# Routing weights of 13 expert chunks loaded by broadcasting DMAs instead of spread by matmuls

## The chip, the cores and the metric

One Trainium2 chip; the program runs on all 8 cores, each on its own quarter of one of the two batches (cores 0 to 3 and 4 to 7), with no exchange between cores. The metric is the device time of the slowest core in microseconds (us). Each core has TensorE (PE, matmuls), VectorE (DVE), ScalarE (ACT), GpSimd (POOL) and SyncE (SP, which here only issues DMAs), each with an instruction queue of its own that it works through in order; they wait for each other on semaphores.

## The reference

A block of three layers on x of 2 x 1024 x 128, in float32:

```
x = x + 0.5 * ffn(layernorm(x))
x = x + attention(layernorm(x))        # 16 heads of 8, ALiBi bias
x = x + 0.5 * ffn(layernorm(x))

def ffn(x):                            # 16 experts of width 64, 2 of them chosen for each token
    logits = sigmoid(x @ gate_w + gate_b)
    values, indices = top_k(logits, 2);  values /= sum(values)
    all = silu(x @ experts_wg) * (x @ experts_wu) @ experts_wd     # every expert, every token
    return x + shared_mlp(x) + sum(values * all[indices])
```

## The kernel before

Each core computes the first feed-forward block for all 1024 tokens of its batch (its keys and values need them), attention for its own 256 tokens as queries, and the second feed-forward block for these 256.

The first block (`ffn1`) works on two slabs of 512 tokens. A slab has nine chunks of the hidden dimension: chunk 0 is the shared expert (64 rows), chunks 1 to 8 hold two experts each (128 rows). The chunks are numbered on through both slabs, n = 0 to 17; n = 0 and n = 9 are the shared ones. The hidden dimension lies on the partitions and the 512 tokens on the columns. Float32 products are made of three fp32r matmuls each, on a high and a low part of both operands. For chunk n:

- `gate_up` (L1112): six PE matmuls into two PSUM banks (gate, up);
- `silu_of` (L693): ACT; `gated_of` (L906): DVE, silu times up, into `gated`, two buffers;
- `weights` (L1152): one PE matmul of a 0/1 matrix (`select`, with entries 0.5) with the routing weights turned to rows (`wT`: 16 experts in three bf16 parts) writes the weight of every token, spread over the 64 partitions of its expert, to the one bank `wt_ps`. Since there is one bank, it waits for the product of the chunk before;
- `hidden_of` (L923): DVE, `gated` in SBUF times that bank, into `hidden`. "Hidden n" below;
- `hidden_high` (L700) rounds it on ACT ("high n"), and `split_hidden` (L421) subtracts on POOL ("low n"), SBUF to SBUF;
- `down` (L1168): three PE matmuls, summed over a slab in `out_ps`; the third needs low n.

`chunks` sets PE's order. In step n it issues `gate_up(n + 2)`, `weights(n + 1)`, what `beside(n)` names, and `down(n - 2)`; at a slab's first step `down` of two chunks. ACT's loop issues `silu_of(n + 1)` and then `hidden_high(n)`. DVE issues gated n, hidden n. POOL issues low n and, between these, small jobs: after low 4 the weights of slab 1 are split into three bf16 parts (`split_weights`, five instructions), after low 5 the query weights are scaled (L606, L607), after low 6 to 9 `q_heads` is set to zero (L613).

Hidden n may be written when low n-3 is done (three buffers), and high n when `down(n - 4)` is done.

The routing of a slab runs on DVE (`route`, L883 to L896), ahead of the chunks for slab 0 and after hidden 3 for slab 1. Its result goes through `split_weights` on POOL, `turn_weights` on PE (L1106, four transposes) and `weights_out` on ACT (L680). For slab 1 these two stand in step 6.

After slab 0: `sum_out` (L707, ACT), `turn_sum` (L1181, PE, in step 11), `update` (L939) and moments (L852, L858) on DVE, `inverse_deviation` and `minus_mean` on POOL (L487 to L497, ahead of low 12), `normalise` on ACT (L670), `turn` on PE (L1087, step 14), and from there keys, query and, after the last chunks, attention. `turn_query` (L1235) needs the query's split (L508, L511) by POOL, which stands between low 15 and low 16.

SP's queue issues all loads at the start, two loads of `decay`, and then from 59 us on the loads of `raw_rows`.

Of the kernel before, what the change touches and what calls it, by code (L numbers as in the profile page):

```python
# [175 lines left out]

def chunk_of(e, ns):

    return e // NCH * N + e % NCH + 1
# [23 lines left out]
def build_program(nc, d, x_in, x_out):  # L203
    with ExitStack() as ctx:
# [69 lines left out]

        raw_gu = probs_all[:, 0:GU]
# [39 lines left out]
        gate_high_s, gate_low_s = sem("route_high"), sem("route_low")  # L315
        v_zeros_s, v_more_zeros_s, v_ones_s = sem("v_zeros"), sem("v_more_zeros"), sem("v_ones")
# [99 lines left out]

        def split_hidden(eng, F, n, done):

            rows = rows_of(n % N)
            eng.wait_ge(F.high_s, n + 1)  # L420
            eng.tensor_tensor(hid_parts[1][n % RING][rows, 0:F.width], hid[n % HID][rows, 0:F.width],  # L421
                              hid_parts[0][n % RING][rows, 0:F.width].bitcast(F32), ALU.subtract).then_inc(done, 1)

        with nc.Block() as block:
# [3 lines left out]
            def _(sp):  # L428
                def load_decay(g):
# [52 lines left out]
            def _(pool):  # L482
# [112 lines left out]
                for n in range(NS * N - 1):  # L595
# [14 lines left out]
                    if n == 4:  # L610
                        split_weights(pool, ffn1, 1)
# [45 lines left out]
            def _(act):  # L657
# [19 lines left out]
                def weights_out(F, s):  # L677
# [3 lines left out]
                                   aux_ps[0:3 * E].bitcast(BF16)[:, F.cols[s]], ACT.Copy).then_inc(F.wt_s, 1)  # L681

# [99 lines left out]
                weights_out(ffn1, 0)  # L782
                for n in range(NS * N):
                    if 2 <= n < NS * N - 1:
                        silu_of(ffn1, n + 1)
                    if n == 6:
                        weights_out(ffn1, 1)
# [55 lines left out]
            def _(dve):  # L843
# [65 lines left out]
                def hidden_of(F, n):  # L909
# [11 lines left out]
                    dve.wait_ge(F.gated_s, e + 1)  # L921
                    dve.wait_ge(F.w_s, e + 1)
# [160 lines left out]
            def _(pe):  # L1083
# [25 lines left out]

                def product(F, out, at, s):  # L1110
# [29 lines left out]
                def weights(F, n):  # L1140
                    s, c = divmod(n, N)
                    e = n - s - 1
                    if c == 0:
# [11 lines left out]
                def down(F, n):  # L1155
# [4 lines left out]
                    if n < 2:  # L1160
                        pe.wait_ge(low_s, n + 2)
                    pe.wait_ge(F.high_s, n + 1)
# [84 lines left out]
                def before(n):  # L1247
# [3 lines left out]
                    if n == 14:  # L1251
                        pe.wait_ge(ffn1.wt_s, NS)
                        turn(norm2[0])

                def beside(n):

                    if n == 6:
                        turn_weights(ffn1, 1)
# [196 lines left out]
def build(nc, shapes):  # L1455

    d = {key: nc.dram_tensor(name, shape, dt, kind="ExternalInput").ap() for key, name, shape, dt in shapes}
    out = nc.dram_tensor("out_0_dram", (OWN, C), F32, kind="ExternalOutput").ap()
    tiled = "(n p) c -> p n c"
    build_program(nc, d, d["x"].rearrange(tiled, p=P), out.rearrange(tiled, p=P))  # L1460
# [20 lines left out]
```

## Time and profile before

| | us |
|---|---|
| three runs | 167.1, 167.57, 169.08 (median 167.57) |
| profiled execution, its own time | 167.59 |
| span of its slowest core (core 6), first to last instruction | 165.5 |
| spans of the eight cores | 163.8 to 165.5 |
| PE busy | 143.0 (86%) |
| DVE, ACT, POOL busy | 104.8, 89.4, 91.5 |

The profile is one execution of the slowest core. Of the 167.59 us, 2.1 lie outside the span. Over the whole span PE has the largest share, and the chain of waits (the work that ended last, followed back step by step to what released it) has 61% of its time on PE. The stage that the change touches lies between 23 us (first `weights` matmul) and 67 us (last `down` of slab 1). TensorE's granted clock is 1.00 in it, that is 2.4 GHz.

### The profile page before, as it was taken

Reading aid. Unit: us, or ns where it says so; the run is one execution under the profiler, and the core shown is the slowest. Engines: PE = TensorE matmul, PEld = TensorE weight load, DVE = VectorE, ACT = ScalarE, POOL = GpSimd, SP = SyncE. Lnnn points to the kernel's source line nnn. Section 1 sums busy time; section 2 is a strip of 40 time slices with the busy share of each in tenths; the row PEclk is TensorE's granted clock in tenths of the full one; section 3 lists DMA queues with packets and bytes.
Section 4 is the critical chain, followed back from the end, with each engine's and each line's share of the span. In section 5 each row is a group of like instructions: output and inputs, shape, how many; then the busy total and the mean of one; then the engine's idle time right before and its main releaser. Section 6 shows DMA issues by size and latency. Waiting matters only on the chain.

```text
span 165.5 us, 2734 instructions; the slowest of 8 cores (163.8 to 165.5 us)
## 1 busy us (share of the span) xinstructions
PE 143.0 (86%) x851; PEld 92.3 (56%) x851; DVE 104.8 (63%) x290; ACT 89.4 (54%) x187; POOL 91.5 (55%) x151
## 2 busy tenths in 40 slices
PE   3967979899999999997989869698989697888981
PEld 1325856576776668655456536354644343658870
DVE  4187868996559466698756757666768111338861
ACT  4035636156564755766955455556666676404740
POOL 8464599389999559528745676733241500020860
PEclk9999999999999999999999999999999999999999
DMA  4899920000000025621203030000000000000001
GB/s 123 218 278 312 306 67 2 4 0 2 0 2 0 4 63 127 152 73 30 63 5 95 0 95 0 0 4 2 0 4 0 0 2 4 0 0 0 4 0 32
DMA packets 6413, 8.57 MB, mean 52 GB/s; under 512 B 800, under 2 KB 4320, under 8 KB 6272
## 3 DMA queue, kind: packets, MB, share of 16 engines
q1 hardware_dynamic: 6400, 8.41, 18.5%
q8 instruction: 7, 0.11, 0.3%
q14 instruction: 6, 0.05, 0.1%
HBM read 5.92 MB, written 0.13 MB: 37 GB/s over the span
## 4 chain that ended last, share of the span: by engine, by line
PE 61%; DVE 11%; ACT 10%; POOL 7%; DMA 4%; issue 4%; SPq 1%; POOLq 1%; DVEq 0%; ACTq 0%
PE psum L1112 15%; PE psum L1344 10%; PE psum L1168 8%; PE psum L1285 6%; PE psum L1324 5%; DMA x<-in_x_dram 4%; ACT probs L754 4%; PE psum L1152 3%; DVE top L969 3%; PE psum L1187 2%; PE psum L1356 2%; PE psum L1297 2%; POOL probs L556 2%; PE psum L1087 1%; DVE x_n L864 1%
## 5 line engine op out<-in xcount | busy, mean ns | idle before, releaser
L754 ACT ACTIVATE probs<-psum 128x512 f32<-128x512 f32 x64 | 35.1, 604 | 18.8 <-PE psum L1324 12.4
L421 POOL TENSOR_TENSOR hidden_low<-hidden,hidden_high 128x512 fp32r<-128x512 f32 (+3 forms) x25 | 28.3, 1135 | 15.8 <-ACT hidden_high L700 15.6
L969 DVE TENSOR_REDUCE top<-psum 128x1 f32<-128x512 f32 x32 | 20.7, 684 | 10.1 <-PE psum L1285 10.1
L1285 PE MATMUL psum<-k_rows,q_heads 128*128 128x512 f32 x64 | 25.7, 415 | 0.0
L976 DVE CUSTOM_DVE_ANT_0 silu<-psum,decay 128x512 f32<-128x512 f32 x32 | 20.3, 685 | 6.4 <-PE psum L1285 6.4
L700 ACT ACTIVATE hidden_high<-hidden 128x512 fp32r<-128x512 f32 (+3 forms) x27 | 15.0, 557 | 13.1 <-DVE hidden L923 13.1
L923 DVE TENSOR_TENSOR hidden<-gated,psum 128x512 f32<-128x512 f32 (+1 forms) x24 | 14.2, 597 | 9.4 <-PE psum L1152 8.7
L1112 PE MATMUL psum<-xT_high,w_gate_up_high 128*128 128x512 f32 (+1 forms) x51 | 19.7, 386 | 0.5 <-DVE gated L906 0.5
L1324 PE MATMUL psum<-q_heads,k_rows 128*128 128x512 f32 x48 | 19.6, 439 | 0.5 <-ACT probs L754 0.3
L525 POOL CAST q_heads<-q_turned 32x256 fp32r<-32x256 f32 x36 | 14.1, 393 | 8.0 <-ACT q_turned L747 6.3
L1112 PE MATMUL psum<-xT_low,w_gate_up_high 128*128 128x512 f32 (+1 forms) x51 | 18.2, 358 | 0.0
L1112 PE MATMUL psum<-xT_high,w_gate_up_low 128*128 128x512 f32 (+1 forms) x51 | 18.2, 357 | 0.0
L1344 PE MATMUL psum<-probs,v 128*32 128x256 f32 x256 | 16.9, 385 | 0.0
L906 DVE TENSOR_TENSOR gated<-silu,psum 128x512 f32<-128x512 f32 (+1 forms) x24 | 14.1, 593 | 2.5 <-ACT silu L693 1.6
L693 ACT ACTIVATE silu<-psum 128x512 f32<-128x512 f32 (+3 forms) x27 | 13.9, 514 | 2.8 <-PE psum L1112 2.8
L1285 PEld LDWEIGHTS psum<-k_rows,q_heads 128*128 128x128 f32 x64 | 11.9, 188 | 5.6 <-issue 2.8
L556 POOL TENSOR_TENSOR probs<-probs,decay_exp 128x512 f32<-128x512 f32 x8 | 10.2, 1277 | 5.6 <-ACT probs L754 5.6
L1324 PEld LDWEIGHTS psum<-q_heads,k_rows 128*128 128x128 f32 x48 | 8.8, 188 | 6.9 <-ACT probs L754 3.9
L1168 PE MATMUL psum<-hidden_high,w_down_high 128*128 128x512 f32 (+3 forms) x27 | 12.3, 457 | 0.0
L1112 PEld LDWEIGHTS psum<-xT_high,w_gate_up_high 128*128 128x128 f32 x51 | 9.7, 190 | 2.9 <-DVE gated L906 1.0
L1192 PE MATMUL psum<-wT 128*128 128x512 bf16 x28 | 9.1, 487 | 2.6 <-DVE wT L1005 2.6
L1344 PEld LDWEIGHTS psum<-probs,v 128*32 128x32 f32 x256 | 6.8, 109 | 6.7 <-issue 2.2
(136 smaller groups left out, 256.4 us busy)
## 6 DMA issues: line engine op xcount, KB each, us to landing
decay_exp<-in_decay_exp_dram SPq DMA_DIRECT2D x1, 1024.0 KB, 12.5
decay<-in_decay_dram SPq DMA_DIRECT2D x4, 256.0 KB, 3.9
raw_rows<-keys_high SPq DMA_DIRECT2D x8, 128.0 KB, 2.6
probs<-in_gate_up_dram SPq DMA_DIRECT2D x1, 640.0 KB, 8.2
x<-in_x_dram SPq DMA_DIRECT2D x2, 256.0 KB, 4.7
probs<-in_down_dram SPq DMA_DIRECT2D x1, 512.0 KB, 6.5
q_all<-in_q_all_dram SPq DMA_DIRECT2D x1, 512.0 KB, 9.6
raw_rows<-keys_low SPq DMA_DIRECT2D x4, 128.0 KB, 2.6
```

The costliest lines, as they stand in the source:

```text
L421: eng.tensor_tensor(hid_parts[1][n % RING][rows, 0:F.width], hid[n % HID][rows, 0:F.width], hid_parts[0][n % RING][rows, 0:F.width].bitcas ...
L525: pool.tensor_copy(q_heads[rows, g, j], q_turned[rows, g]).then_inc(done, 1)
L700: act.activation(hid_parts[0][n % RING][rows, 0:F.width], hid[n % HID][rows, 0:F.width], ACT.Copy).then_inc(F.high_s, 1)
L754: act.activation(probs[:, w % SLOTS, 2 * pair:2 * pair + 2], score_of(u).rearrange("p (j t) -> p j t", j=2), ACT.Exp).then_inc(exp_s, 1)
L923: dve.tensor_tensor(to, gated[e % 2][:, 0:F.width], weights_of(F, e), ALU.mult).then_inc(F.hid_s, 1)
L969: dve.tensor_reduce(top[:, b:b + 1], tile_of(b), AX_X, ALU.max).then_inc(tile_free_s, 1)
L976: dve.tensor_tensor_reduce(junk[:, b % 2], tile_of(b), table, 1.0, -3.0e38, ALU.add, ALU.max, top[:, b:b + 1]).then_inc(tile_free_s, 1)
L1112: ins = pe.matmul(out, w_gu[a][:, at:at + P], xT[b][:, F.cols[s]], start=(k == 0), stop=(k == 2))
L1168: ins = pe.matmul(out_ps[:, 0:F.width], w_dn[a][rows, at:at + C], hid_parts[b][n % RING][rows, 0:F.width], start=(c == 0 and k == 0), stop ...
L1285: pe.matmul(tile_of(b), q_heads[:, g, j, i * P:(i + 1) * P], k_rows[:, g, at:at + SLAB], start=True, stop=True).then_inc(tile_s, 1)
L1324: ins = pe.matmul(score_of(u), k_rows[:, g, at:at + P], q_heads[:, g, heads].rearrange("p j t -> p (j t)"), start=True, stop=True)
L1344: ins = pe.matmul(acc_ps[j * JW:(j + 1) * JW], v_tiles[:, p * TPS + s, at:at + JW], probs[:, w % SLOTS, j], start=(s == 0), stop=(s == TPS ...
```

## The change

For 13 chunks (slab 0: chunks 4 to 8, that is n = 4 to 8; slab 1: chunks 1 to 8, n = 10 to 17) the `weights` matmul is left out and DVE multiplies `gated` with a buffer in SBUF, `spread_all`, that SP's queue has loaded. The three first expert chunks of slab 0 keep the matmul. For this

- PE turns the weights of a slab, unsplit float32, into 16 rows (`turn_route_rows`, four transposes; slab 0 in step 0 beside what was there, slab 1 in step 5 in place of `turn_weights` in step 6);
- ACT copies the 16 rows to SBUF, halved (`route_rows_out`; slab 0 ahead of high 0, slab 1 between silu 6 and high 5, in place of `weights_out` ahead of high 6);
- SP stores them to DRAM (32 KB), waits for that, and loads each row to 64 partitions, in six groups of chunks (`SPREAD`), two DMAs each, one for each half of the partitions: 1.31 MB for slab 0 (0.52 for chunks 4 and 5, 0.79 for 6 to 8), 2.10 MB for slab 1;
- POOL's `split_weights` of slab 1 becomes one instruction, `scale_weights`.

`spread_all` lies where the raw weights lay, and has room for eight chunks; the last two groups wait for the chunks of slab 0 whose place they take.

```diff
+SPREAD = ((0, 4, 5), (0, 6, 8), (1, 1, 1), (1, 2, 3), (1, 4, 6), (1, 7, 8))
+def spread_slot(c):
+    return (c - SPREAD[0][1]) % NCH
...
+        def scale_weights(eng, F, s):
+            t = F.tiles[s]
+            eng.wait_ge(F.chosen_s, s + 1)
+            scale = inv[:, t].unsqueeze(2).to_broadcast([P, F.tps, E])
+            eng.tensor_tensor(sig[:, t, 0:E], wts[:, t], scale, ALU.mult).then_inc(F.parts_s, 1)
...
+                def store_route_rows(s):
+                    sp.wait_ge(rows_turned_s, s + 1)
+                    sp.dma_start(route_rows[s], turned_rows[s]).then_inc(rows_stored_s, 16)
+                    sp.wait_ge(rows_stored_s, 16 * (s + 1))
+
+                def spread(k):
+                    s, lo, hi = SPREAD[k]
+                    at, many = spread_slot(lo), hi - lo + 1
+                    rows = route_rows[s].rearrange("(c h) t -> h c t", h=2)
+                    for half in range(2):
+                        sp.dma_start(spread_all[half * I:(half + 1) * I, at:at + many],
+                                     rows[half, lo - 1:hi].unsqueeze(0).to_broadcast([I, many, SLAB])
+                                     ).then_inc(spread_s[k], 16)
...
+                store_route_rows(0)
+                sp.wait_ge(low_s, len(PIECES) - 1)
+                sp.wait_ge(last_low_s, 1)
+                spread(0)
+                spread(1)
                 sp.wait_ge(zeros_s, 4)
                 for g in range(DECAYS):
                     load_decay(g)
+                store_route_rows(1)
+                spread(2)
+                spread(3)
+                for k in (4, 5):
+                    sp.wait_ge(ffn1.hid_s, SPREAD[k][2] + 1)
+                    spread(k)
...
                     if n == 4:
-                        split_weights(pool, ffn1, 1)
+                        scale_weights(pool, ffn1, 1)
...
+                def route_rows_out(s):
+                    act.wait_ge(rows_ps_s, s + 1)
+                    act.activation(turned_rows[s], (out_ps, aux_ps)[s][0:E], ACT.Copy, scale=0.5).then_inc(rows_turned_s, 1)
...
                 weights_out(ffn1, 0)
+                route_rows_out(0)
...
-                    if n == 6:
-                        weights_out(ffn1, 1)
+                    if n == 5:
+                        route_rows_out(1)
...
                     dve.wait_ge(F.gated_s, e + 1)
+                    if F is ffn1 and spread_of(s, c) is not None:
+                        dve.wait_ge(spread_s[spread_of(s, c)], 32)
+                        dve.tensor_tensor(to, gated[e % 2], spread_all[:, spread_slot(c)], ALU.mult).then_inc(F.hid_s, 1)
+                        return
                     dve.wait_ge(F.w_s, e + 1)
...
+                def turn_route_rows(s):
+                    pe.wait_ge(ffn1.parts_s, s + 1)
+                    if s > 0:
+                        pe.wait_ge(ffn1.wt_s, 1)
+                    to = (out_ps, aux_ps)[s]
+                    for k, n in enumerate(tiles_of(s)):
+                        ins = pe.transpose(to[0:E, k * P:(k + 1) * P], sig[:, n, 0:E], ident)
+                    ins.then_inc(rows_ps_s, 1)
...
-                    if c == 0:
+                    if c == 0 or (F is ffn1 and spread_of(s, c) is not None):
                         return
...
                 def beside(n):
-                    if n == 6:
-                        turn_weights(ffn1, 1)
+                    if n == 0:
+                        turn_route_rows(0)
+                    if n == 5:
+                        turn_route_rows(1)
```

Where instructions come to stand. PE's queue around the turning of slab 1's weights; L1112 is gate and up, L1152 the weights, L1106 the turning, L1168 down. Before, in steps 5 and 6 (from the last matmul of up 8 on):

```order
L1112 MATMUL psum<-xT_low,w_gate_up_high 128x512
L1152 MATMUL psum<-wT,select 128x512
L1106 MATMUL psum<-identity_bf,wts_parts 48x128 x4
L1168 MATMUL psum<-hidden_high,w_down_high 128x512
L1168 MATMUL psum<-hidden_high,w_down_low 128x512
L1168 MATMUL psum<-hidden_low,w_down_high 128x512
```

Now, from the last matmul of up 7 on (L1180 gate and up, L1175 the turning, L1238 down):

```order
L1180 MATMUL psum<-xT_low,w_gate_up_high 128x512
L1175 MATMUL psum<-early,sigmoid 16x128 x4
L1238 MATMUL psum<-hidden_high,w_down_high 128x512
L1238 MATMUL psum<-hidden_high,w_down_low 128x512
L1238 MATMUL psum<-hidden_low,w_down_high 128x512
L1180 MATMUL psum<-xT_high,w_gate_up_high 128x512
```

The weights matmul is gone, and the turning, with its wait for POOL, stands one step earlier: ahead of `down(3)` and `gate_up(8)`.

ACT's queue at the same place, before, from silu 6 on (L693 silu, L700 high, L680 the copy of the turned weights):

```order
L693 ACTIVATE silu<-psum 128x512
L700 ACTIVATE hidden_high<-hidden 128x512
L693 ACTIVATE silu<-psum 128x512
L680 ACTIVATE wT<-psum 48x512
L700 ACTIVATE hidden_high<-hidden 128x512
```

Now, from silu 6 on (L747 silu, L754 high, L735 the copy):

```order
L747 ACTIVATE silu<-psum 128x512
L735 ACTIVATE q_turned<-psum 16x512
L754 ACTIVATE hidden_high<-hidden 128x512
L747 ACTIVATE silu<-psum 128x512
L754 ACTIVATE hidden_high<-hidden 128x512
```

The copy stands ahead of high 5 and silu 7, where it stood ahead of high 6 and silu 8.

SP's queue between the last load of the start and the first `raw_rows`, now:

```order
L502 DMA decay_exp<-in_decay_exp_dram 128x2048
L456 DMA route_rows_dram<-q_turned 16x512
L464 DMA probs<-route_rows_dram 64x2x512 x2
L464 DMA probs<-route_rows_dram 64x3x512 x2
L471 DMA decay<-in_decay_dram 128x4x128 x2
L456 DMA route_rows_dram<-q_turned 16x512
L464 DMA probs<-route_rows_dram 64x512 x2
L464 DMA probs<-route_rows_dram 64x2x512 x2
L464 DMA probs<-route_rows_dram 64x3x512 x2
L464 DMA probs<-route_rows_dram 64x2x512 x2
```

Before, only the row with `decay` (there L432) stood between these; `probs` is the tensor in which `spread_all` lies.

## Rows read from the trace of the kernel before

**Rows 1.** Head of the profile page.

```profile
span 165.5 us, 2734 instructions; the slowest of 8 cores (163.8 to 165.5 us)
```

**Rows 2.** Chain of waits, 20 to 80 us: start us, us, engine and line.

```profile
31.48 0.69 DVE gated L906
...
35.51 0.23 PE psum L1152
...
46.08 1.40 PE psum L1112 x6
...
47.71 0.44 PE psum L1181 x4
...
55.58 0.44 PE psum L1087 x4
...
61.43 0.70 DVE hidden L923
...
62.56 1.41 PE psum L1168 x6
63.97 0.87 PE psum L1235 x8
```

**Rows 3.** Timeline of POOL: start us, us, engine, line, operation [idle before <-releaser].

```profile
24.92 3.79 POOL L421 TENSOR_TENSOR hidden_low<-hidden,hidden_high 64x512 fp32r<-64x512 f32 x3
29.10 1.28 POOL L421 TENSOR_TENSOR hidden_low<-hidden,hidden_high 128x512 fp32r<-128x512 f32 x1 [0.39 <-ACT hidden_high L700]
33.74 1.30 POOL L421 TENSOR_TENSOR hidden_low<-hidden,hidden_high 128x512 fp32r<-128x512 f32 x1 [3.36 <-ACT hidden_high L700]
...
35.16 0.57 POOL L409 TENSOR_TENSOR wts_parts<-wts,inv 128x64 bf16<-128x64 f32 x1
...
36.99 1.73 POOL L421 TENSOR_TENSOR hidden_low<-hidden,hidden_high 128x512 fp32r<-128x512 f32 x1
...
41.05 0.96 POOL L613 MEMSET q_heads<- 128x1024 f32 x1
...
44.11 1.29 POOL L421 TENSOR_TENSOR hidden_low<-hidden,hidden_high 128x512 fp32r<-128x512 f32 x1
...
51.01 0.23 POOL L487 TENSOR_SCALAR var_eps<-mean_var 128x4 f32<-128x4 f32 x1
...
62.27 0.87 POOL L511 TENSOR_TENSOR q_all<-q_full,q_all 128x256 f32<-128x256 f32 x1
```

**Rows 4.** Timeline of DVE, same columns.

```profile
29.25 1.16 DVE L889 COPY two<-top 128x8 f32<-128x8 f32 x1
...
32.25 0.69 DVE L923 TENSOR_TENSOR hidden<-gated,psum 128x512 f32<-128x512 f32 x1
...
34.23 1.36 DVE L932 SCALAR_TENSOR_TENSOR x<-x_n,x 128x512 f32<-128x512 f32 x1
...
64.25 0.69 DVE L421 TENSOR_TENSOR hidden_low<-hidden,hidden_high 128x512 fp32r<-128x512 f32 x1 [0.76 <-ACT hidden_high L700]
```

**Rows 5.** Timeline of ACT, same columns.

```profile
23.21 0.59 ACT L680 ACTIVATE wT<-psum 48x512 bf16<-48x512 bf16 x1 [2.07 <-PE psum L1106]
...
53.00 1.65 ACT L670 ACTIVATE x_n<-x,minus_mean_rstd,rstd 128x128 f32<-128x128 f32 x4
```

**Rows 6.** DMA issues: transfer, KB each, median us from issue to landing.

```profile
decay<-in_decay_dram SPq DMA_DIRECT2D x4, 256.0 KB, 3.9
raw_rows<-keys_high SPq DMA_DIRECT2D x8, 128.0 KB, 2.6
...
raw_rows<-keys_high SPq DMA_DIRECT2D x8, 64.0 KB, 2.1
...
out_dram<-x SPq DMA_DIRECT2D x1, 128.0 KB, 2.1
```

**Rows 7.** Stretches: busy us of the engines, TensorE clock, DMA share, GB/s.

```profile
61.00:62.00 1.00, 0.98 (x5) 0.48 (x3) 0.57 (x1) 0.00 (x0) 1.00 (x2) 1.00 0.77 199
```

**Rows 8.** Timeline of SP's queue, issue of two DMAs.

```profile
59.26 1.33 SPq L440 DMA_DIRECT2D raw_rows<-keys_high  x2
```

More of the change, by code:

```diff
@@ L174, in columns, with spread_of @@
     return views
+SPREAD = ((0, 4, 5), (0, 6, 8), (1, 1, 1), (1, 2, 3), (1, 4, 6), (1, 7, 8))
+def spread_of(s, c):
+    return next((k for k, (slab, lo, hi) in enumerate(SPREAD) if slab == s and lo <= c <= hi), None)
+def spread_slot(c):
+    return (c - SPREAD[0][1]) % NCH
 def chunk_of(e, ns):
@@ L200, with build_program @@
 LAST = NS * NG
-def build_program(nc, d, x_in, x_out):
+def build_program(nc, d, x_in, x_out, route_rows):
     with ExitStack() as ctx:
@@ L273, in build_program @@
         yT = out_sb[:, OWN:2 * OWN]
+        spread_all = probs_all[:, 0:NCH * SLAB].rearrange("p (c t) -> p c t", c=NCH)
+        turned_rows = [q_turned.rearrange("p g t -> p (g t)")[0:E, s * SLAB:(s + 1) * SLAB] for s in range(NS)]
         raw_gu = probs_all[:, 0:GU]
@@ L315, in build_program @@
         gate_high_s, gate_low_s = sem("route_high"), sem("route_low")
+        rows_ps_s, rows_turned_s, rows_stored_s = sem("route_rows_psum"), sem("route_rows_turned"), sem("route_rows_stored")
+        spread_s = [sem(f"route_spread_{k}") for k in range(len(SPREAD))]
         v_zeros_s, v_more_zeros_s, v_ones_s = sem("v_zeros"), sem("v_more_zeros"), sem("v_ones")
@@ L1161, in down @@
                         pe.wait_ge(low_s, n + 2)
+                    if F is ffn1 and n == 0:
+                        pe.wait_ge(rows_turned_s, 1)
                     pe.wait_ge(F.high_s, n + 1)
@@ L1251, in before @@
                     if n == 14:
-                        pe.wait_ge(ffn1.wt_s, NS)
+                        pe.wait_ge(rows_turned_s, NS)
                         turn(norm2[0])
                 def beside(n):
-                    if n == 6:
-                        turn_weights(ffn1, 1)
+                    if n == 0:
+                        turn_route_rows(0)
+                    if n == 5:
+                        turn_route_rows(1)
                     if n == 14:
@@ L1458, in build @@
     out = nc.dram_tensor("out_0_dram", (OWN, C), F32, kind="ExternalOutput").ap()
+    route_rows = nc.dram_tensor("route_rows_dram", (NS, E, SLAB), F32, kind="Internal").ap()
     tiled = "(n p) c -> p n c"
-    build_program(nc, d, d["x"].rearrange(tiled, p=P), out.rearrange(tiled, p=P))
+    build_program(nc, d, d["x"].rearrange(tiled, p=P), out.rearrange(tiled, p=P), route_rows)
 def kernel(**inputs):
```

## The prediction, made before the changed kernel ran

> **What bounds the kernel.** I read the chain of waits first. Its span is 165.5 us [rows 1], and between 33 and 61 us it is PE throughout: gate and up, down, and between them a weights matmul at 0.23 each [rows 2]. So the 13 removed matmuls lie on the path, and what they free looks like 13 x 0.23 = 3.0 us. The chain leaves PE at two places in the stage: up to 31.48, where gated 4 waits for DVE's routing of slab 1, and at 61.43, where the last weights matmul waits for hidden 16 [rows 2]. Then I read the timelines of the three other engines, since a PE that gets shorter is caught up by the next one. POOL is the narrow one: low 8 ends at 44.11 + 1.29 = 45.40 and the last down of slab 0 that needs it ends at 46.08 [rows 2, 3]. Its third matmul starts 0.4 before that end, so POOL is 0.3 ahead there, no more.
>
> The same timelines show a second thing. DVE's L932, which reads two operands in SBUF, takes 1.36, from 34.23 to 35.59 [rows 4]; POOL's low 4, which also reads SBUF, runs to 33.74 + 1.30 = 35.04 [rows 3]. POOL's L409 then ends at 35.73, just after L932. DVE's copy L889 ends at 30.41, 0.03 behind low 3 (29.10 + 1.28). Low 5 takes 1.73 in place of 1.29. Each stands still until the other engine's instruction is over. The hidden product of before takes 0.69 beside low, with one operand in PSUM [rows 4]. The changed one has both in SBUF: 13 instructions join those that exclude POOL's.
>
> **The start of slab 0.** New on the path: four fp32 transposes on PE, 0.44 (as L1181) [rows 2], and ACT's copy of 16 x 512, which I price as L680, 0.59 [rows 5]. The copy stands ahead of high 0 and waits for the transposes, which follow the first weights matmul. L680 ends at 23.80, the transposes at about 24.65, the copy at 25.3, high 0 at 25.9; low 0 starts at 25.9 for 24.92, one us later. POOL's idle 0.39 ahead of low 3 takes up a part: low 3 ends at 31.0 for 30.38 [rows 3]. L889 ends with it, so gated 4 starts at 32.1 for 31.48: **+0.6**. The weights matmul of chunk 4 lies in the same stall and saves nothing.
>
> **The loads.** The rows are in SBUF at 25.3. The store is priced by the store of the output, 2.1 [rows 6], though it is 32 KB and not 128: 27.5. A DMA takes SP about 0.65 to issue [rows 8], so data flow from about 28.6. As rate I take 199 GB/s, what the queue moved with transfers back to back [rows 7]; the slow end is 67, a 256 KB load charged with its whole 3.9 [rows 6]; between them lies 131, the 64 KB more that cost 0.5 [rows 6]. At 199 the first group (0.52 MB) lands at 28.6 + 2.6 + 0.7 = 31.9 and the second (1.31 MB in all) at 28.6 + 6.6 + 0.7 = 35.9. I take the fast end because these loads too are issued back to back from one queue. The loads of `decay` behind them are wanted only by attention.
>
> **Hidden 4 to the turning.** Hidden 4 starts at 32.9, one us after its load. Hidden 5 follows at 34.24, when low 4 wants to start (34.36, 0.6 later than before). Low 4 waits for it, to 34.9, and ends at 36.2. L932, ready at 34.8, waits for low 4 and ends 0.55 later, at 36.75. `scale_weights`, behind low 4 on POOL, waits for L932: 36.9. PE has ended up 7 at 35.51 + 0.6 - 0.23 = 35.9 and stands at the turning, which is one step earlier than before: idle 1.0, then 0.44, to 37.35. With down 3, gate and up 8 and down 4 (0.7 + 1.4 + 0.7) PE is at 40.15, for 39.3 before: **+0.8**, although three matmuls are gone. Behind PE's turning, ACT's copy ends at 38.05, high 5 at 38.6, and low 5 starts at 38.7 for 36.99 [rows 3].
>
> **POOL to the end of slab 0.** From the start of low 5 to the end of low 8 POOL has 45.40 - 36.99 - 0.45 = 7.96 of own work, without a gap: four lows, the query weights, two memsets of 0.96 [rows 3]. So low 8 ends at 46.7 if no hidden product stands in its way and at 48.1 if 7 and 8 both do, at 0.69 each. I take one: 47.4, and the last down of slab 0 ends at 47.7 for 46.08 [rows 2]: **+1.6**. The four instructions that `scale_weights` saves on POOL, 1.5 us, are used up by the later start.
>
> **Slab 1.** POOL needs 5.5 from low 8 to low 11, so `inverse_deviation` starts at 53.0 for 51.01 [rows 3], and ACT normalises from 55.0 to 56.65 for 53.00 to 54.65 [rows 5]. PE alone would be at `turn` at 47.7 + 9.5 - 4 x 0.23 = 56.3, for 55.58. It ends it at 56.9 for 56.02: +0.9. From there to the end of down 15 it took 7.95. Three more weights matmuls and the wait for hidden 16 go: 0.23, and 0.81 where the stretch from 61.05 to 62.56 shrinks to the 0.70 of down 13 [rows 2]. That gives 63.8 for 63.97: -0.2. But `turn_query` follows, which needs the query's split on POOL: it ended at 63.14 [rows 3], keys are 0.7 later, and one collision puts it at 64.5, +0.7. I take the middle, **+0.3**, and after `turn_query` (L1235) [rows 2] nothing is changed. Against the profiled execution's own 167.59 this is 167.9; the median of the runs is 167.57, the same within 0.1. The forecast's own range is -0.5 (no collision after hidden 5) to +2.5 (the other seven products of slab 1 each take something from POOL, which has to do low 9 to 12 without gaps), 167.1 to 170.1.
>
> **Rules weighed.** The row first: a DVE product of 512 with both operands in SBUF takes 0.69, and one with PSUM 0.69 too [rows 4], so I let the duration stand. The Trainium skill (VectorE: DVE Perf Modes, The TRN2 errata) gives 58 cycles of fixed cost from SBUF and 120 from PSUM; by it hidden 4 and 5 would be 0.13 shorter together and the sum 167.8. The exclusion is shown by L932, L409 and low 5 above. The Trainium skill (SBUF — State Buffer, Who interferes with whom) says that a VectorE instruction with two SBUF inputs and a GpSimd one that reads SBUF hold one port in turn, and that a GpSimd write alone is free of it; by that rule, the trace agrees, and the memsets are where a hidden product costs nothing.
>
> **Rival A, the ports don't matter (faster).** Hidden products and lows fall beside each other, or this operation doesn't exclude POOL. For it: in slab 1 the products no longer wait for PE and can start any time. Against it: L932. Then `scale_weights` ends at 36.05, low 5 starts at 37.8, low 8 ends at 45.8, the last down of slab 0 at 46.1; `turn` ends at 55.4, and the query's split lies 1.4 earlier: 166.1. If also nothing but PE counted, 3.0 less 0.44 for the new transposes, 165.0.
>
> **Rival B, the loads are late (slower).** Sixteen engines read the same few 2 KB rows over and over, a pattern for which the trace has no row. Hidden 6 wants the second group at 37.4. It is late below 1.31 MB / (37.4 - 28.6 - 0.7 us) = 160 GB/s, inside my bounds. At 131 it comes at 39.3, and half of that passes on, 168.9. At 100 it comes at 42.4, five us late, and the 2.1 MB of slab 1 keep the queue busy to 63, behind their products too; hidden 6 holds DVE, high 6, low 6 and PE: +4.5, 172.4. At 67 it would be past 180. The Trainium skill (DMA: Bandwidth & Descriptors, Latency and other measured facts) has loads in lockstep at a large power-of-two pitch fall to 103 GB/s, by aliasing of HBM channels as it infers; if reading one row 64 times is like that, B's 172.4 is the time. No run here shows it.
>
> **Rival C, nothing moves.** The weights matmuls sat in time that PE waits for anyway: 167.6. Against it: rows 2, where 12 of 13 stand in an unbroken chain.
>
> **Numbers.** Forecast 0.52, A 0.24, B 0.19, C 0.05. The predicted time is 167.9. The range 165.9 to 171.2 leaves out the faster third of A (0.08) and the larger part of B (0.12). Over 2% (3.4 us, about what a measurement of this kernel tells from no change) faster: 0.02. Slower: 0.15, nearly all from B. Within: 0.83.
>
> **What would show it.** Right: PE idle about 1 us ahead of L1175 at 36, released by POOL; hidden rows of 0.8 to 1.9 beside lows, and lows of 1.5 to 2; low 8 ending 1 to 3 us later than 45.40; PE waiting for low in the downs of slab 0. Wrong: all hidden rows at 0.69 (A); DVE waiting for `route_rows_dram` ahead of hidden 4, 6, 11 or 13 (B). I would also be wrong if DVE, held up by POOL, gated PE's up products in slab 1, which I have priced at nothing since gated stands two chunks ahead.

## The result and the profile after

| | before | changed |
|---|---|---|
| median, us (4 runs each) | 167.52 | 171.81 (171.03 to 172.91) |
| ratio, 95% interval | | 1.0243 (1.0157 to 1.0329) |
| again, beside the variants | 168.24 (29 runs) | 172.42 (6 runs), 1.0237 (1.0186 to 1.0287) |
| span of the slowest core | 165.5 | 169.7 |
| spans of the eight cores | 163.8 to 165.5 | 164.5 to 169.7 |

The change costs 2.4%, about 4 us. Some executions of every kernel are some per cent longer, with cores at a lower granted clock; the ratios, and the times of the experiments, leave these out, before and changed alike, and of one variant (no loads) one run is left.

The page after (core 7) with the span, the busy shares and the chain's shares; the span answers to [rows 1]:

```profile
span 169.7 us, 2726 instructions; the slowest of 8 cores (164.5 to 169.7 us)
PE 143.7 (85%) x842; PEld 94.1 (55%) x842; DVE 105.4 (62%) x290; ACT 89.7 (53%) x188; POOL 93.0 (55%) x147
...
PE 43%; POOL 22%; ACT 11%; issue 6%; DMA 6%; DVE 6%; SPq 3%; POOLq 1%; ACTq 0%; DVEq 0%
```

PE had 61% of the chain; now 43%, and POOL has 22%. But this page is of one core, and cores differ by 5 us (core 7 also began the stage at the lower of the two clock levels, 1.2 GHz: 0.50 from 24 to 28 us). So I compare each core with itself, by two stretches: from its first weights matmul to `turn_query` ("the stage"), and from there to the projection after attention ("attention"). The group of each line gives its first start. Core 3 before, then after (columns: line, count, shortest/median/longest ns, first and last start):

```profile
L1152 PE MATMUL psum<-wT,select x24: 272/391/393, 22.8 to 157.6; 96*128 96x512 bf16 x16, 96*128 96x256 bf16 x8
L1235 PE MATMUL psum<-early,q_all x8: 272/272/273, 62.8 to 63.5; 128*128 128x128 f32 x8
```

```profile
L1220 PE MATMUL psum<-wT,select x11: 273/284/392, 21.0 to 157.9; 96*128 96x256 bf16 x8, 96*128 96x512 bf16 x3
L1305 PE MATMUL psum<-early,q_all x8: 272/273/328, 62.6 to 63.4; 128*128 128x128 f32 x8
```

The stage takes 62.8 - 22.8 = 40.0 before and 62.6 - 21.0 = 41.6 after. Core 3 is the plain case: its loads come in time and its clock is 1.00 between 20 and 66 us. On the eight cores the median is 39.9 before, 42.2 after (41.5 to 42.9). Attention takes 79.1 before and 79.6 after on seven cores, 81.1 on core 7.

**Where PE stands.** What PE waited for on core 3 after, between 20 and 66 us (us in total, times, longest):

```profile
PE psum L1180 <- DVE gated L961: 1.6, 1, 1.6
...
PE psum L1238 <- POOL hidden_low L446: 1.1, 1, 1.1
PE psum L1175 <- POOL sigmoid L440: 0.9, 1, 0.9
```

Before, in the same stage of core 3, the first was 0.5 and the other two were not there:

```profile
PE psum L1112 <- DVE gated L906: 0.5, 1, 0.5
```

POOL, DVE and ACT of core 3 after (start us, us, engine, line, operation [idle before <- releaser]; answers to [rows 3, 4, 5]):

```profile
23.05 5.01 POOL L446 TENSOR_TENSOR hidden_low<-hidden,hidden_high 64x512 fp32r<-64x512 f32 x4 [0.95 <-ACT hidden_high L754]
32.10 1.72 POOL L446 TENSOR_TENSOR hidden_low<-hidden,hidden_high 128x512 fp32r<-128x512 f32 x1 [4.04 <-ACT hidden_high L754]
...
33.95 0.57 POOL L440 TENSOR_TENSOR sigmoid<-wts,inv 128x64 f32<-128x64 f32 x1
...
39.20 1.65 POOL L446 TENSOR_TENSOR hidden_low<-hidden,hidden_high 128x512 fp32r<-128x512 f32 x1
...
43.85 1.26 POOL L446 TENSOR_TENSOR hidden_low<-hidden,hidden_high 128x512 fp32r<-128x512 f32 x1
...
61.70 0.86 POOL L561 TENSOR_TENSOR q_all<-q_full,q_all 128x256 f32<-128x256 f32 x1
```

```profile
25.84 2.28 DVE L938 TENSOR_SCALAR sigmoid<-wts 128x64 f32<-128x64 f32 x1
...
29.83 0.68 DVE L961 TENSOR_TENSOR gated<-silu,psum 128x512 f32<-128x512 f32 x1
...
32.59 1.78 DVE L991 SCALAR_TENSOR_TENSOR x<-x_n,x 128x512 f32<-128x512 f32 x1
...
53.27 1.55 DVE L979 TENSOR_TENSOR hidden<-gated,probs 128x512 f32<-128x512 f32 x1
```

```profile
21.86 0.59 ACT L735 ACTIVATE q_turned<-psum 16x512 f32<-16x512 f32 x1 [0.92 <-PE psum L1175]
...
35.22 0.59 ACT L735 ACTIVATE q_turned<-psum 16x512 f32<-16x512 f32 x1 [2.71 <-PE psum L1175]
```

The same core before, POOL and then DVE:

```profile
23.91 3.79 POOL L421 TENSOR_TENSOR hidden_low<-hidden,hidden_high 64x512 fp32r<-64x512 f32 x3
28.06 1.29 POOL L421 TENSOR_TENSOR hidden_low<-hidden,hidden_high 128x512 fp32r<-128x512 f32 x1 [0.36 <-ACT hidden_high L700]
...
43.08 1.27 POOL L421 TENSOR_TENSOR hidden_low<-hidden,hidden_high 128x512 fp32r<-128x512 f32 x1
...
61.23 0.88 POOL L511 TENSOR_TENSOR q_all<-q_full,q_all 128x256 f32<-128x256 f32 x1
```

```profile
24.96 0.69 DVE L923 TENSOR_TENSOR hidden<-gated,psum 128x512 f32<-128x512 f32 x1 [0.34 <-PE psum L1152]
...
27.23 0.52 DVE L883 TENSOR_SCALAR sigmoid<-wts 128x64 f32<-128x64 f32 x1
...
30.44 0.68 DVE L906 TENSOR_TENSOR gated<-silu,psum 128x512 f32<-128x512 f32 x1
```

Read the rows after from the top. ACT's copy of slab 0's rows waits 0.92 for its transposes and puts high 0 one us later. Lows 0 to 3 then run without a gap, from 23.05 to 28.06. L938 (the first instruction of the routing, L883 before) has started at 25.84 and ends at 28.12, when the fourth low is over. Before, it ended at 27.75, in the gap between low 2 (to 27.70) and low 3; on core 7 after, where no low stood beside it, it took 0.19. Gated 4 starts 29.83 - 21.0 = 8.8 us after the first weights matmul, for 30.44 - 22.8 = 7.6 before. From there on a hidden product or L991 next to a low makes one of the two longer, and POOL, which had 0.3 us of slack in slab 0, is late.

**The loads.** Core 1: SP's queue (the store at 25.39), and hidden 4 and hidden 11 on DVE.

```profile
25.39 0.33 SPq L456 DMA_DIRECT2D route_rows_dram<-q_turned  x1
28.39 2.54 SPq L464 DMA_DIRECT2D probs<-route_rows_dram  x4
```

```profile
34.51 0.69 DVE L979 TENSOR_TENSOR hidden<-gated,probs 128x512 f32<-128x512 f32 x1 [1.09 <-DMA probs<-route_rows_dram]
...
49.63 0.69 DVE L979 TENSOR_TENSOR hidden<-gated,probs 128x512 f32<-128x512 f32 x1 [1.42 <-DMA probs<-route_rows_dram]
```

The store holds the loads for 3.0 us here and for 1.6 on core 3. The rate is about the 199 GB/s of the prediction: 231 on core 3 (row below: busy us of PE, PEld, DVE, ACT, POOL, then clock, DMA share, GB/s), 193 on core 1 between 45 and 50 us at a share of 1.00.

```profile
40.00:45.00 5.00, 4.03 (x18) 2.87 (x16) 2.67 (x4) 2.05 (x4) 5.00 (x5) 1.00 0.94 231
```

DVE waited for loads on five of the eight cores (0.6 to 2.5 us in all), on three not at all: for hidden 4 on cores 1, 2 and 4, for hidden 6 on 5 and 7, for hidden 11 on core 1 alone. The three without a wait have the stages of 41.5 to 41.6. The store is not the whole of it: on core 4 it took 1.6, but with the loads issued at 27.51 the queue moved 12 GB/s between 28 and 30 us. Why data started late there stays open.

### The profile page after: what moved, and what is told of

Read it like the earlier page. It is cut to its first block, busy times and chain, and to the rows that moved or that the text cites. A ratio compares the mean times of both kernels' runs of the same rounds, so it can differ in the third digit from the quotient of the medians.

```text
span 169.7 us, 2726 instructions; the slowest of 8 cores (164.5 to 169.7 us)
## 1 busy us (share of the span) xinstructions
PE 143.7 (85%) x842; PEld 94.1 (55%) x842; DVE 105.4 (62%) x290; ACT 89.7 (53%) x188; POOL 93.0 (55%) x147
## 4 chain that ended last, share of the span: by engine, by line
PE 43%; POOL 22%; ACT 11%; issue 6%; DMA 6%; DVE 6%; SPq 3%; POOLq 1%; ACTq 0%; DVEq 0%
POOL hidden_low L446 11%; PE psum L1416 9%; PE psum L1357 7%; DMA probs<-in_gate_up_dram 6%; PE psum L1180 6%; PE psum L1396 5%; ACT probs L808 3%; DVE top L1028 2%; PE psum L1257 2%; POOL q_heads L663 2%; PE psum L1238 2%; PE psum L1428 2%; ACT x_n L720 2%; ACT hidden_high L754 2%; PE psum L1369 2%
## 5 line engine op out<-in xcount | busy, mean ns | idle before, releaser
L446 POOL TENSOR_TENSOR hidden_low<-hidden,hidden_high 128x512 fp32r<-128x512 f32 (+3 forms) x25 | 29.7, 1189 | 18.2 <-ACT hidden_high L754 18.2
L1357 PE MATMUL psum<-k_rows,q_heads 128*128 128x512 f32 x64 | 26.6, 429 | 0.0
L754 ACT ACTIVATE hidden_high<-hidden 128x512 fp32r<-128x512 f32 (+3 forms) x27 | 14.9, 557 | 13.9 <-DVE hidden L979 8.2
L1396 PE MATMUL psum<-q_heads,k_rows 128*128 128x512 f32 x48 | 20.4, 454 | 0.5 <-ACT probs L808 0.3
L1180 PE MATMUL psum<-xT_high,w_gate_up_high 128*128 128x512 f32 (+1 forms) x51 | 20.4, 399 | 0.0
L1180 PE MATMUL psum<-xT_high,w_gate_up_low 128*128 128x512 f32 (+1 forms) x51 | 19.0, 372 | 0.0
L1180 PE MATMUL psum<-xT_low,w_gate_up_high 128*128 128x512 f32 (+1 forms) x51 | 18.8, 368 | 0.0
L747 ACT ACTIVATE silu<-psum 128x512 f32<-128x512 f32 (+3 forms) x27 | 13.7, 511 | 1.5 <-PE psum L1180 1.5
L979 DVE TENSOR_TENSOR hidden<-gated,probs 128x512 f32<-128x512 f32 x13 | 11.4, 877 | 3.1 <-POOL hidden_low L446 1.6
L1238 PE MATMUL psum<-hidden_low,w_down_high 128*128 128x512 f32 (+3 forms) x27 | 10.2, 378 | 1.8 <-POOL hidden_low L446 1.7
L1180 PEld LDWEIGHTS psum<-xT_high,w_gate_up_high 128*128 128x128 f32 x51 | 10.2, 200 | 2.1 <-issue 0.7
L1180 PEld LDWEIGHTS psum<-xT_low,w_gate_up_high 128*128 128x128 f32 x51 | 10.0, 197 | 1.7
L1180 PEld LDWEIGHTS psum<-xT_high,w_gate_up_low 128*128 128x128 f32 x51 | 10.1, 197 | 1.3
```

Source lines behind the costliest of these rows:

```text
L747: act.activation(silu[n % HID][rows, 0:F.width], gate, ACT.Silu).then_inc(F.silu_s, 1)
L754: act.activation(hid_parts[0][n % RING][rows, 0:F.width], hid[n % HID][rows, 0:F.width], ACT.Copy).then_inc(F.high_s, 1)
L1180: ins = pe.matmul(out, w_gu[a][:, at:at + P], xT[b][:, F.cols[s]], start=(k == 0), stop=(k == 2))
L1357: pe.matmul(tile_of(b), q_heads[:, g, j, i * P:(i + 1) * P], k_rows[:, g, at:at + SLAB], start=True, stop=True).then_inc(tile_s, 1)
L1396: ins = pe.matmul(score_of(u), k_rows[:, g, at:at + P], q_heads[:, g, heads].rearrange("p j t -> p (j t)"), start=True, stop=True)
```

## The experiments

Three theories. **Ports**: DVE's hidden product with two SBUF operands and POOL's lows exclude each other, and POOL sets the pace. **Moves**: the turnings and copies, which stand elsewhere or are new. **Loads**: the rows come late. The stage of the median core, with attention behind it, tells them apart better than the time, which is the slowest of eight cores:

| kernel | stage, us: median (8 cores) | attention | ratio to before (95%) |
|---|---|---|---|
| before | 39.9 | 79.1 | 1 |
| before without the 13 matmuls | 38.3 (38.3 to 39.8) | 79.2 | 0.9935 (0.9894 to 0.9977) |
| before, product with SBUF | 41.8 (41.7 to 43.3) | 79.5 | 1.0130 (1.0075 to 1.0186) |
| the change | 42.2 (41.5 to 42.9) | 79.6 | 1.0243 |
| the change, run again | 42.1 (41.5 to 42.3) | 79.6 | 1.0237 |
| no loads | 41.7 (41.0 to 41.7) | 79.6 | one run, 172.0 us |
| product with PSUM | 40.1 (39.4 to 40.6) | 79.2 | 0.9998 (0.9954 to 1.0041) |
| product with PSUM, no loads | 39.7 (39.6 to 39.8) | 79.2 | 0.9989 (0.9948 to 1.0031) |
| the same, slab 0's rows not turned | 38.5 (38.4 to 38.9) | 79.2 | 0.9873 (0.9797 to 0.9949) |
| turning in step 6 | 41.8 (41.1 to 42.8) | 79.6 | 1.0134 (1.0079 to 1.0189) |
| gated in PSUM | 40.6 (39.7 to 41.1) | 79.2 | 1.0029 (0.9990 to 1.0067) |
| slab 1 alone | 39.2 (39.2 to 39.6) | 79.6 | 0.9991 (0.9959 to 1.0023) |
| slab 1 alone, gated in PSUM | 38.4 (38.4 to 39.9) | 79.2 | 0.9944 (0.9910 to 0.9978) |
| the last, run again | 38.4 (38.4 to 39.8) | 79.2 | 0.9936 (0.9902 to 0.9970) |

In most kernels, one to four cores show an attention longer by 1.4 to 1.5 us at a lower granted clock ("Open" below); the attention column leaves these out. In three traces (product with PSUM and no loads, slab 1 alone, and the last row) one core starts its stage at 29.4 to 29.8 us, the others at 21.0 to 25.0; its stage and attention are like theirs.

### Product with PSUM

```diff
-dve.tensor_tensor(to, gated[e % 2], spread_all[:, spread_slot(c)], ALU.mult)
+dve.tensor_tensor(to, gated[e % 2], wt_ps, ALU.mult)
```

> The changed kernel with all its loads and waits, but hidden of the 13 chunks multiplies gated with the PSUM bank wt_ps (what the third weights matmul of slab 0 left there) in place of spread_all: the routing weights of 13 chunks are wrong, everything else is computed. DVE's products no longer have both operands in SBUF. Theory 1 (DVE's products and POOL's lows exclude each other, POOL becomes the bound): the stretch from the first weights matmul to turn_query falls from 41.6 us on undisturbed cores to 40.2 or less (before: 39.9), the stretch from there to the projection from 79.6 to 79.1 us, the hidden products all take 0.69 us, lows 1.30; time about 2 us less than the change, near 170. Theory 2 (late loads): the loads and DVE's waits for them stay, so the time stays within 0.5 us of the change. Theory 3 (the turning one step earlier): also stays, PE still stands 0.9 us or more at it.

Measured: 168.6 for 168.7 of before in the session, ratio 0.9998; stage 40.1, attention 79.2. The whole loss against before is gone with one operand, though DVE still waits for loads on six cores, up to 4.7 us in all. Ports hold. On core 3 (line, count | busy us, mean ns | idle), and below the rows of the change on the same core:

```profile
L446 POOL TENSOR_TENSOR hidden_low<-hidden,hidden_high 128x512 fp32r<-128x512 f32 x15 | 19.2, 1292 | 9.2 <-ACT hidden_high L754 9.2
...
L979 DVE TENSOR_TENSOR hidden<-gated,psum 128x512 f32<-128x512 f32 x13 | 8.9, 688 | 3.3 <-POOL hidden_low L446 1.4 <-DMA probs<-route_rows_dram 1.0
...
L938 DVE TENSOR_SCALAR sigmoid<-wts 128x64 f32<-128x64 f32 x1 | 2.3, 2289 | 0.0
```

```profile
L446 POOL TENSOR_TENSOR hidden_low<-hidden,hidden_high 128x512 fp32r<-128x512 f32 x15 | 20.7, 1387 | 8.0 <-ACT hidden_high L754 8.0
...
L979 DVE TENSOR_TENSOR hidden<-gated,probs 128x512 f32<-128x512 f32 x13 | 11.2, 858 | 2.6 <-POOL hidden_low L446 1.6
```

Lows 1292 and products 688, for 1387 and 858 of the change. L938 is as long as in the change, so it has a cause of its own.

### No loads

```diff
-store_route_rows(0) ... spread(k)      # all of it in SP's queue
-dve.wait_ge(spread_s[spread_of(s, c)], 32)
-spread_all[:, spread_slot(c)]
+spread_all[:, spread_slot(c) % 6]      # the first six slots: they hold old weights
```

> The changed kernel without the stores and loads of the routing rows and without the waits for them; the turning on PE and the copy on ACT stay; hidden of the 13 chunks multiplies with old raw weights in SBUF, so both operands still lie in SBUF and the routing weights of 13 chunks are wrong. Theory 2 (late loads): cores that waited for loads lose 0.4 to 1.4 us of the stretch from the first weights matmul to turn_query, and all eight cores come to 41.5 to 41.7; the time falls by about 1 us to 170.8. Theory 1 (exclusion): that stretch stays at 41.5 on undisturbed cores, 1.6 over before, and the time stays more than 2 us over before. If the loads were the whole cause, 167.5.

Measured: 172.0 in the one run, not 170.8. The stage did what was expected, 41.4 to 41.7 on seven cores and 41.0 on core 6, at a clock of 1.00; its slowest core spans 169.8, since that core's attention took 81.0. Loads cost the median core 0.4 us and core 1 1.3; they are not the cause of the loss.

```profile
L967 DVE TENSOR_TENSOR hidden<-gated,probs 128x512 f32<-128x512 f32 x13 | 11.1, 851 | 2.7 <-POOL hidden_low L446 1.6
```

### Before without the 13 matmuls

```diff
-if c == 0:
+if c == 0 or (F is ffn1 and spread_of(s, c) is not None):   # PE: no matmul; DVE: no wait for it
```

> The kernel before without the 13 weights matmuls and DVE's waits for them, nothing in their place: hidden reads what is in wt_ps, so the routing weights of 13 chunks are wrong. It is the most that taking the matmuls away can give. If PE alone sets the stage: 13 x 0.23 = 3.0 us less, 164.5. If POOL, 0.3 us ahead of PE in slab 0, takes over at once and slab 1 is held by its lows: 0.5 to 1.5 us less, 166 to 167. Within 0.3 of before if the matmuls sat in time that PE waits for anyway.

Measured: stage 38.3, ratio 0.9935. The 3.0 us of PE work are worth 1.6 us in the stage. Of the three figures the middle one held.

### Before, product with SBUF

```diff
-dve.tensor_tensor(to, gated[e % 2][:, 0:F.width], weights_of(F, e), ALU.mult)
+dve.tensor_tensor(to, gated[e % 2][:, 0:F.width], spread_all[:, spread_slot(c) % 6], ALU.mult)   # the 13 chunks
```

> The kernel before with one edit: hidden of the same 13 chunks takes old raw weights in SBUF as second operand, with the same wait for the weights matmul, which is still made; the routing weights of 13 chunks are wrong. The exclusion theory (DVE's products and POOL's lows stand in each other's way, POOL becomes the bound): 1 to 2.5 us slower than before; since the product still waits for its matmul it collides more often than in the change. First weights matmul to turn_query 41 to 42 us for 39.9, hidden products up to 1.5 us. Theory of the turning one step earlier, theory of late loads: neither is here, so as before within 0.5 us.

Measured: 1.3% slower, stage 41.8 (+1.9), attention +0.4. The port alone, in the kernel before, costs what it costs in the change. Core 3:

```profile
L434 POOL TENSOR_TENSOR hidden_low<-hidden,hidden_high 128x512 fp32r<-128x512 f32 x15 | 21.0, 1405 | 6.4 <-ACT hidden_high L713 6.4
...
L937 DVE TENSOR_TENSOR hidden<-gated,probs 128x512 f32<-128x512 f32 x13 | 12.7, 976 | 5.9 <-PE psum L1166 5.2
```

### Turning in step 6

```diff
-if n == 5:   # turn_route_rows(1) on PE, route_rows_out(1) on ACT
+if n == 6:
```

> The change with the turning of slab 1 on PE, and the copy on ACT, back in step 6, where the weights were turned before. Everything is computed. Theory 3 (the earlier place is what costs): PE's wait of 0.9 to 1.6 us for POOL's scale_weights goes, 1 us off the stretch to turn_query, 170.8. Exclusion theory: PE then waits for low 3 or low 4 in the downs instead, POOL's work is the same, and the time stays within 0.5 us of the change; the loads of slab 1 come 1.8 us later, which may cost another 0.5 at hidden 10.

Measured: 170.2 (ratio 1.0134), less than either theory had. The stage speaks against the one that said 1 us less: its median is 41.8 for 42.1 or 42.2, and on the two cores without a wait for loads at a clock of 1.00 it is 41.4 and 41.5, for 41.5 to 41.6. PE's wait for `scale_weights` is gone, but the wait for low of 1.0 stays and hidden products average 1181 ns on core 1 for 881 on the same core of the change: more of them meet a low. The one step earlier costs 0.1 to 0.4 us. The ratio was taken in another session than the change's, and the rest of the 1% between them I can't assign.

### Product with PSUM, no loads; and then without slab 0's turning

```diff
 # first: the edits of "product with PSUM" and "no loads" together
 # second, in addition:
-if n == 0:
-    turn_route_rows(0)
-route_rows_out(0)
-pe.wait_ge(rows_turned_s, 1)
```

> The change without the stores and loads of the routing rows and the waits for them, and with the PSUM bank wt_ps as second operand of hidden: of the change only the removed matmuls, the turnings and copies are left; the routing weights of 13 chunks are wrong. With ports and loads both gone: 39.4 to 39.8 us from the first weights matmul to turn_query on all cores (the spread of 39.4 to 40.6 in the run with loads goes), 0 to 0.5 us below before, 167 to 167.5. What is left between it and the kernel without matmuls, 38.3 us, 1.1 to 1.5 us, is the price of turning and copying the rows. If instead it equals the 38.3, the loads were that price.

> The run with the PSUM bank as second operand and without stores and loads (only the removed matmuls and the moves of the change were left in it), and now also without slab 0's turning on PE and copy on ACT ahead of high 0; slab 1's turning in step 5 and POOL's single scale_weights stay. The routing weights of 13 chunks are wrong. Theory: the copy at the start is the whole price of the moves: low 0 starts one us earlier, L938 takes 0.52 in place of 2.29, gated 4 comes 1.2 us earlier after the first weights matmul, and the stretch to turn_query falls from 39.7 to 38.3 to 38.5 us, the value without any turning; time 166 to 167, about 0.8% less than the run with the copy. Rival: slab 1's turning one step earlier is the price; then the stretch stays at 39.3 or more and PE still waits 0.5 us for scale_weights.

Measured: 39.7 on all cores, then 38.5. The first has 1.4 over the kernel without matmuls, the second 0.2. So slab 0's turning and copy cost 1.2, slab 1's 0.2, net of the four instructions that POOL is spared. L938 and gated 4 in the first (core 3, whose first weights matmul starts at 23.9) and L926 and gated 4 in the second (core 0, 22.9):

```profile
28.73 2.29 DVE L927 TENSOR_SCALAR sigmoid<-wts 128x64 f32<-128x64 f32 x1
...
32.73 0.68 DVE L950 TENSOR_TENSOR gated<-silu,psum 128x512 f32<-128x512 f32 x1
```

```profile
27.35 0.52 DVE L926 TENSOR_SCALAR sigmoid<-wts 128x64 f32<-128x64 f32 x1
...
30.56 0.68 DVE L949 TENSOR_TENSOR gated<-silu,psum 128x512 f32<-128x512 f32 x1
```

8.8 us after the first weights matmul with the copy, 7.7 without. The rival fell: PE still waits 0.5 for `scale_weights`, and the stage is 38.5 all the same.

### Gated in PSUM, and slab 1 alone

```diff
 # gated_of, for the 13 chunks:
+dve.wait_ge(F.hid_s, chunk_of(e - 1, F.ns) + 1)
+dve.tensor_tensor(wt_ps, silu[n % HID], up_of(F, e), ALU.mult).then_inc(F.gated_s, 1)
 # hidden_of:
-dve.tensor_tensor(to, gated[e % 2], spread_all[:, spread_slot(c)], ALU.mult)
+dve.tensor_tensor(to, wt_ps, spread_all[:, spread_slot(c)], ALU.mult)
 # slab 1 alone:
-SPREAD = ((0, 4, 5), (0, 6, 8), (1, 1, 1), (1, 2, 3), (1, 4, 6), (1, 7, 8))
+SPREAD = ((1, 1, 1), (1, 2, 3), (1, 4, 6), (1, 7, 8))
```

> The change with one edit: gated of the 13 chunks is written to the PSUM bank wt_ps, which is free there, and hidden multiplies it with the loaded rows; every product of DVE then has one operand in PSUM. Because there is one bank, gated waits for the hidden product before it. Everything is computed. Exclusion theory: like the run that took the PSUM bank as second operand: 39.5 to 40.5 us from the first weights matmul to turn_query, hidden products 0.69, time 167.5 to 168, 2.4% less than the change, if a product written to PSUM costs what one written to SBUF costs. If DVE's write to PSUM is what keeps POOL off, or is dearer, it stays near 170. It cannot reach the 166.4 of the kernel without the matmuls, since the copy ahead of high 0 and the turning one step earlier are still there.

> The change for slab 1 alone (8 chunks), with gated in PSUM as in the run beside it; slab 0 is as before, so there is no turning and copy at the start and 1.31 MB less are loaded; SP loads all of slab 1 as soon as its rows are stored. Everything is computed. If the loss of the start (the copy of slab 0's rows ahead of high 0, gated 4 1.2 us late) matters: gated 4 comes 7.6 us after the first weights matmul as before, L938 takes less than 2.28, and the time falls below that of the run beside it, 166.5 to 167.3. If POOL alone sets the stage, 167.5 as before, and no gain.

Measured: 1.0029 and 0.9944. With gated in PSUM the cost of the port is gone (stage 40.6), but slab 0's copy (1.2) and loads (DVE waits on six cores, up to 3.7) eat what the matmuls give. Slab 1 alone, with 8 matmuls removed, reaches the stage of the kernel without the 13, 38.4 for 38.3, on six cores; the other two began it at a granted clock of 0.66 and 0.69 (20 to 24 us). Lows and products on core 2:

```profile
L446 POOL TENSOR_TENSOR hidden_low<-hidden,hidden_high 128x512 fp32r<-128x512 f32 x15 | 19.3, 1288 | 8.0 <-ACT hidden_high L748 8.0
...
L976 DVE TENSOR_TENSOR hidden<-psum,probs 128x512 f32<-128x512 f32 x8 | 5.5, 692 | 1.1 <-POOL hidden_low L446 0.5
```

### The change again, slab 1 alone both ways

> The change itself, unedited, beside the variants on the same chip, to measure differences of under 1%. Expected: 1.2 to 2.4% over before, 169.5 to 171.5.

> The change for slab 1 alone (8 chunks), with gated in SBUF as in the change, so that hidden excludes POOL's lows in slab 1 alone. Everything is computed. Exclusion theory: the run with gated in PSUM had 38.4 us from the first weights matmul to turn_query and 79.2 from there to the projection; here 38.8 to 40 and 79.6, time 0.8 to 2 us above it and within 1% of before. If the loss of the change came from slab 0's part (copy at the start, loads that are wanted early) and not from the ports, it equals the run with gated in PSUM.

> The change for slab 1 alone with gated in PSUM, run again in more rounds, beside the change: 0.3 to 0.9% faster than before (it was 0.9944), 2 to 3% faster than the change; 38.4 us from the first weights matmul to turn_query wherever the clock is 1.00.

Measured in one session: 1.0237, 0.9991, 0.9936. Port exclusion in slab 1 alone costs 39.2 - 38.4 = 0.8 in the stage and 0.4 in attention; the products average 959 ns with it (core 0). The version with slab 1 alone and gated in PSUM beats both kernels: 0.6% under before, 3% under the change.

## Why the prediction was wrong

**The sum by the runs.** For the median core, by its stage: 13 matmuls -1.6, slab 1's turning +0.2, slab 0's turning and copy +1.2, ports +2.0 (39.7 to 41.7 without loads, 40.1 to 42.1 with them), loads +0.4: 42.1 for 39.9. Ports in attention +0.4. That is 2.6 us. In ten runs of the change the median core spans 166.9 to 167.0 (medians of the two sessions), for 164.8 over 64 runs of the kernel before: +2.2, near the sum. The slowest core spans 169.7 to 170.3 for 166.1: +3.6 to 4.2. So 1.4 to 2.0 us of the 4 are scatter: the time is that of the slowest core, and in the change it lies farther from the median one. The prediction had +0.3 for all of it.

Point by point:

- **What bounds** held: POOL takes over from PE, and the 13 matmuls give much less than 3.0. Rival A and Rival C are out: lows of up to 1.74 and products of up to 1.55 are in the trace, and the matmuls are worth 1.6. One reading was wrong but did no harm: the hidden product at 32.25 in [rows 4] does not stand beside a low (POOL is idle until 33.74); the one at 24.96 on core 3, shown above, does, and takes 0.69 too.
- **The start of slab 0, +0.6: measured +1.2.** The term had the copy right, one us on high 0. It let only L889 wait, until low 3 ends. It missed that lows without a gap between them hold an earlier instruction, L938, through the rest of low 2 and all of low 3, and that the whole link of instructions behind it then comes after low 3.
- **Hidden 4 to the turning** held where the signs were named: PE idle 0.9 ahead of L1175 (predicted 1.0), low 4 at 1.72, L991 late until 34.37.
- **POOL to the end of slab 0, +1.6** was the right place and sign: PE waits 1.1 for low in the last down of slab 0. Counted from the first weights matmul, that third matmul starts on core 3 at 45.16 - 21.0 = 24.2, for 44.65 - 22.8 = 21.9 before: +2.3. The extra 0.7 is about what gated 4 brought. Before, then after:

```profile
44.65 0.39 PE L1168 MATMUL psum<-hidden_low,w_down_high 128*128 128x512 f32 x1
```

```profile
45.16 0.51 PE L1238 MATMUL psum<-hidden_low,w_down_high 128*128 128x512 f32 x1 [1.13 <-POOL hidden_low L446]
```

- **Slab 1, +0.3 at `turn_query`: measured +1.6 with loads in time.** This is the largest missed term of one core. About half of it came in from slab 0 (low 8 ends 2.6 later, not 2.0, and PE's last down 2.3, not 1.6). The rest is slab 1's own: counting one collision put the query's split at 64.5, +0.7, and I then took the middle of +0.7 and -0.2, though PE waits for the split and the later of the two decides. From the end of low 8 to the end of the split POOL took 62.56 - 45.11 = 17.45, for 62.11 - 44.35 = 17.76 before; the prediction had 64.5 - 47.4 = 17.1. Products 10 to 17 had 0.92, 1.55, 1.13 and 1.32 beside 0.69 on core 3; PE waited 0.5 for L561 at `turn_query`. The upper end of my own range, +2.5, had these.
- **Nothing after `turn_query`: +0.4 to 0.5.** Hidden 16 and 17 fall together with the query's casts and low 16; POOL is 0.9 longer there (L558 1.12 and low 16 1.73 on core 3), and attention takes longer. All six traces with two SBUF operands in slab 1 have it, none with a PSUM operand has.
- **The loads** were to cost nothing. The rate was about my 199 GB/s (193 to 231). But slab 0's store took 2.9 to 3.3 on four cores, and not 2.1, from its issue to the next one's (1.6 to 1.8 on the other four), and a group of 256 KB lands 5.8 after its issue where I had 3.9 with one load alone [rows 6]. On five cores DVE waited. Rival B's event came, but not by the rate, and at a tenth of its price: +0.4 on the median core, up to 1.3.
- **The slowest core: +1.4 to 2.0, priced at nothing.** I summed one core and called it the time. The slowest core lies 2.8 to 3.4 us over the median one in the change, 1.3 before. What makes it so stays open. Late loads alone don't: product with PSUM kept every load and wait and has 1.0, and the one run without loads has 3.0. In the trace of the change the cores that start the stage late also have the long stages (starts 23.9 to 24.4, stages 42.4 to 42.9); before, the two long stages (40.7 and 41.5) fell on cores that started at 21.5 and 21.4. In the second trace of the change this order is not there.
- **The chances.** "Over 2% slower" had 0.15, nearly all of it for late loads. It came about by the ports, slab 0's copy and the scatter, none of which was given that much.

**Open.** Part of the spread is the clock. Core 7 of the page, then core 1, in the same stretch (clock, DMA share, GB/s at the end):

```profile
100.00:120.00 20.00, 16.91 (x127) 10.10 (x128) 11.92 (x22) 10.39 (x22) 10.30 (x23) 0.91 0.04 12
```

```profile
100.00:120.00 20.00, 16.47 (x132) 9.81 (x132) 12.63 (x24) 11.14 (x25) 11.66 (x25) 1.00 0.05 14
```

That dip goes with 1.5 us of attention on the slowest core (81.1 for 79.6). Its clock is at the lower level, 0.50, between 112 and 114 us; PE had been busy for 0.6 of the 2 us from 108 to 110, but on core 1 for 0.4, and its clock stayed at 1.00. Such dips come in the kernel before too: a core's mean clock is under 0.985 in 10% of the cases in its 64 runs, 14% in ten runs of the change, 6 to 25% in the variants with several runs. Whether the change makes them more frequent can't be told from that. The rule of the Trainium skill (VectorE: DVE Perf Modes, The TRN2 errata) that would shorten SBUF products showed nothing: 0.69 with two SBUF operands alone, 0.69 with one. The rule on the shared port (the Trainium skill, SBUF — State Buffer, Who interferes with whom) decided the case, and the runs agree: products with one PSUM operand take 688 ns and leave lows at 1292, those with two SBUF operands 858 and 1387.

## What to carry to other kernels

Before an elementwise product loses its PSUM operand, count the other engine's SBUF work beside it: here 13 products of 0.69 cost 2.4 us, more than the 3.0 us of matmuls they replaced were worth (1.6). If rows must come from SBUF, put the other operand in PSUM: a free bank made the port cost vanish. And price a change on the slowest of eight cores, not on one: here 1.4 to 2.0 us of the loss lie between the two. New waits on DMAs cost the median core 0.4 and core 1 up to 1.3; applied only where the data are ready early, here slab 1, they are at most 1.2 on one to four cores, and the stage stays at 38.4.

## What the runs showed of the hardware

- A short DVE instruction with one operand, in SBUF (L938, 128x64), stood through the rest of one low of POOL and all of the next, which ran back to back: 2.28 us, for 0.19 with no low beside it. With 0.36 us between the lows, as before, it took 0.52 and ended in the gap. It did not get in between two lows that followed each other at once.
- A DVE product of silu and a PSUM operand takes 692 ns written to PSUM, 682 written to SBUF (gated in PSUM, core 3), and POOL's lows stay at 1.29 us.
- DMAs that load one row to 64 partitions moved 231 GB/s (core 3, 40 to 45 us) and 193 (core 1, 45 to 50 us), for 199 of other loads before: no collapse from reading the same bytes.
- Slab 0's store of 32 KB to DRAM held SP for 1.6 to 1.8 us on four cores and 2.9 to 3.3 on four, with nothing between; slab 1's for 1.6 to 1.7 on all eight.
